# A Mamba-2 mixer with two gated MLPs on one core: state decays by transfers through memory, the mask copied by ScalarE, and another order in the chunk loop

## The chip, the core and the metric

One core of a Trainium2 chip runs the whole program. The metric is the device time of one execution in microseconds; the median over several executions is given, and the profile is of one of them. TensorE multiplies into PSUM (eight banks of 128 x 512 f32); VectorE, ScalarE and GpSimd do the elementwise work; SyncE issues the DMAs.

## What is computed

The input is `x`, 1024 tokens of 512 features. The reference, cut to what matters:

```
h   = x + mamba2(rmsnorm(x, ln1_w))
out = h + (silu(h2 @ gate.T) * (h2 @ up.T)) @ down.T      # h2 = rmsnorm(h, ln2_w)
x   = layernorm(x + out);  x = layernorm(x + ffn(x))

mamba2: z, xs, B, C, dt = split(x @ w_in.T)
  xs, B, C = silu(causal_conv4(...));  dt = softplus(dt + dt_bias)
  a = -exp(A_log) * dt;  cs = cumsum(a) within each chunk of 128 tokens, per head (4 heads)
  att = (C B^T) * exp(cs_q - cs_k) for k <= q, else 0
  Y = att (dt*X) + exp(cs_q) * (C . S_prev) + D*X
  S = exp(cs_last) * S_prev + sum_k exp(cs_last - cs_k) * B_k (dt*X)_k
  return (Y * silu(z)) @ w_out.T
```

There are eight chunks; the state S (128 x 128 per head) runs through them in order.

## The kernel before, in words

All engines run programs written out by hand, in the order in which their instructions stand; semaphores tie them together. Products with weights use three passes (`three`: high x high, high x low, low x high parts of f32), 512 columns each. `resid`, `act_hi` and `act_lo` hold tokens and their split transposes.

*First half.* TensorE projects tokens 0 to 511 through 11 tiles of `w_in` (`project(0, i)`: the step sizes `dt`, six convolution tiles, four `z` tiles). ScalarE empties the two banks (`leave`), VectorE does the convolution taps (`taps`), ScalarE the silu (`conv_silu`). The step sizes are transposed (`dt_t`), summed with their bias (`dt_bias_sum`), and `softplus` ends in `a_hl`, the high and low parts of `a`. SyncE loads weight pairs in a fixed order; ScalarE's `split_pair` rounds a pair to its high part, VectorE's `pair_rest` takes the rest, and for the first half's five pairs the rest is saved to memory (`save_rest`) and loaded again for the second half (`load_rest`).

*Chunk loop* (`for it in range(NCH)` on each engine). For chunk n:

- GpSimd's `tri_times_a(n)` makes `r_hl`, the triangle times `a`.
- TensorE's `scores(n)` puts into bank `B_D` a mask (a pass with `ident_r` and `never`, L612) and the strict sums of `a` (two passes, L615); into `B_E` the running sums in every row (two passes with `ones`, L621); into `B_S` the product of C and B (L625).
- ScalarE's `exps(n)` takes the exponential of `B_D` (`decay`, L946) and of `B_E` (`carry`, L949) and copies carry's last column (`carry_last`, L952).
- GpSimd's `decays(n)` makes `to_end` from `decay` and `ce` = `carry` times C. VectorE's `attention(n)` makes `att`. ScalarE's `scale_x(n)` makes `xs`.
- TensorE's `mix(n)` adds state times `ce` (eight products, L635) and `att` times X (L639) in `B_Y`, and the new state term in `B_ST` (L645). VectorE's `update_state(n)` does S.
- `y_gate`, `y_hi`, `y_rest` gate and split y; `out_proj(n)` follows in the next iteration; `hidden(n)` adds the residual; ScalarE's `square_hid` and GpSimd's `rms_of` give the second norm's factor, `h2_norm` applies it, `h2_t` transposes it, `h2_hi` and `h2_lo` split it. GpSimd also adds `hid` to `resid` there.

Between these steps the second half's projections are spread over iterations -1 to 2 (`BETWEEN`, `fill`, `leave_between`), the second half's taps over iterations 0 to 2, and `softplus(1)` stands at the end of iteration 1. From iteration 3 on an iteration has no projection. Both halves' step sizes pass through bank `B_D`, so `scores(2)` waits for `dt_sum` 5. h2's transposes stand two iterations behind their chunk, at the end of the iteration, in bank 0 for chunks 1 to 4.

Behind the loop come the first gated steps (`gate_up`, `down_step`) with the last chunks' remainders between them, and then the two MLPs in units, which the change doesn't touch.

## Time and profile before

| | us |
|---|---|
| median of 3 executions | 542.62 (542.45 to 543.53) |
| profiled execution | 542.38 |
| its span on the core | 540.7 |

| engine | busy, us | share of the span |
|---|---|---|
| TensorE products (PE) | 527.1 | 97% |
| TensorE weight loads (PEld) | 462.4 | 86% |
| VectorE (DVE) | 446.3 | 83% |
| ScalarE (ACT) | 331.1 | 61% |
| GpSimd (POOL) | 90.3 | 17% |

The page also follows the chain of work that ended last back to the start: 91% of the span lies on TensorE, 3% on VectorE, 2% is issue, 1% each DMA, GpSimd and ScalarE. The shares are means over a span of unlike stages: the mixer ends at about 145 us. The granted clock of TensorE was at its upper level (2.4 GHz) in every stretch of the mixer.

### The profile page before, as it was taken

The page shows a single profiled execution, that of the slowest core. Times are in us where ns is not written, and L with a number is a line of the kernel's source. Part 1 is how long each engine was busy: PE and PEld are TensorE (multiplying, and loading weights), DVE is VectorE, ACT ScalarE, POOL GpSimd, SP SyncE. Part 2 cuts the span into 40 slices and gives each one's busy share as a digit, 9 for nine tenths or more (in the row PEclk, how much of TensorE's full clock was granted, in tenths as well). Part 3 has the DMA queues.
Part 4 walks back from the last instruction along what each step waited for, and adds up shares of the span by engine and source line. Part 5 has one row for each costly group of instructions (what it writes and reads, how often), then busy time and mean ns, then how long its engine had stood idle before and what let it go on. Part 6 is the DMA issues. An engine that isn't in the chain of part 4 may idle for free.

```text
span 540.7 us, 8831 instructions
## 1 busy us (share of the span) xinstructions
PE 527.1 (97%) x3278; PEld 462.4 (86%) x3278; DVE 446.3 (83%) x664; ACT 331.1 (61%) x522; POOL 90.3 (17%) x138
## 2 busy tenths in 40 slices
PE   7998999999999999999999999999999999999995
PEld 6885677777778999999999999999999988999983
DVE  4995879877778989879887898889978999978765
ACT  6787757654745656555667655566576665576642
POOL 5305322574300000000050000000500000140003
PEclk9999999999999999999999999999999999999998
DMA  8545522100301433222233322223333224322602
GB/s 269 172 145 195 175 79 98 61 0 1 136 21 68 167 118 113 82 84 82 110 118 116 118 80 80 82 113 118 116 118 102 84 69 158 108 61 106 213 2 78
DMA packets 14298, 56.96 MB, mean 105 GB/s; under 512 B 1840, under 2 KB 1840, under 8 KB 11184
## 3 DMA queue, kind: packets, MB, share of 16 engines
q1 hardware_dynamic: 14256, 56.40, 30.1%
q8 instruction: 26, 0.43, 0.3%
q14 instruction: 16, 0.13, 0.1%
HBM read 51.67 MB, written 4.72 MB: 104 GB/s over the span
## 4 chain that ended last, share of the span: by engine, by line
PE 91%; DVE 3%; issue 2%; DMA 1%; POOL 1%; ACT 1%; SPq 0%; POOLq 0%; DVEq 0%; ACTq 0%
PE bank L519 28%; PE bank L521 28%; PE bank L520 27%; PE bank L526 2%; PE bank L635 1%; PE bank L639 1%; PE bank L625 1%; PE bank L645 1%; DMA resid<-in_x 1%; PE bank L621 1%; DMA pair_raw<-in_pairs 1%; PE bank L615 1%; DVE xbc L1315 0%; DVE att L1368 0%; DVE bn L1652 0%
## 5 line engine op out<-in xcount | busy, mean ns | idle before, releaser
L519 PE MATMUL bank<-t_hi,pair_hi 128*128 128x256 f32 x276 | 78.1, 283 | 1.6 <-issue 0.9
L521 PE MATMUL bank<-t_hi,pair_lo 128*128 128x256 f32 x276 | 77.4, 281 | 0.0
L520 PE MATMUL bank<-t_lo,pair_hi 128*128 128x256 f32 x276 | 77.3, 280 | 0.0
L519 PE MATMUL bank<-down_hi,g_hl 128*128 128x512 f32 x196 | 76.8, 392 | 0.1
L521 PE MATMUL bank<-down_hi,g_hl 128*128 128x512 f32 x196 | 76.7, 391 | 0.0
L520 PE MATMUL bank<-down_lo,g_hl 128*128 128x512 f32 x196 | 76.6, 391 | 0.0
L519 PE MATMUL bank<-act_hi,pair_hi 128*128 128x512 f32 (+1 forms) x204 | 73.0, 358 | 0.1
L521 PE MATMUL bank<-act_hi,pair_lo 128*128 128x512 f32 (+1 forms) x204 | 69.7, 342 | 0.0
L520 PE MATMUL bank<-act_lo,pair_hi 128*128 128x512 f32 (+1 forms) x204 | 69.5, 341 | 0.0
L1029 ACT ACTIVATE down_hi<-down_raw 128x1024 fp32r<-128x1024 f32 (+1 forms) x23 | 24.0, 1042 | 70.8 <-PE bank L521 70.8
L1516 DVE TENSOR_TENSOR pair_lo<-pair_raw,pair_hi 128x1024 fp32r<-128x1024 f32 x48 | 58.4, 1218 | 0.0
L474 POOL TENSOR_SCALAR rstd<-mv 128x1 f32<-128x1 f32 x12 | 5.3, 445 | 303.4 <-DVE mv L1654 302.6
L1104 ACT ACTIVATE pair_hi<-pair_raw 128x1024 fp32r<-128x1024 f32 x48 | 50.7, 1057 | 7.1 <-PE bank L521 6.6
L519 PEld LDWEIGHTS bank<-t_hi,pair_hi 128*128 128x128 f32 x276 | 51.9, 188 | 2.5 <-issue 1.3
L520 PEld LDWEIGHTS bank<-t_lo,pair_hi 128*128 128x128 f32 x276 | 52.0, 188 | 0.0
L521 PEld LDWEIGHTS bank<-t_hi,pair_lo 128*128 128x128 f32 x276 | 52.0, 188 | 0.0
L519 PE MATMUL bank<-act_hi,raw_hi 128*128 128x256 f32 x184 | 51.6, 280 | 0.0
L521 PE MATMUL bank<-act_hi,raw_lo 128*128 128x256 f32 x184 | 51.4, 279 | 0.0
L520 PE MATMUL bank<-act_lo,raw_hi 128*128 128x256 f32 x184 | 51.3, 279 | 0.0
L1464 DVE TENSOR_TENSOR down_lo<-down_raw,down_hi 128x1024 fp32r<-128x1024 f32 (+1 forms) x23 | 27.5, 1195 | 27.9 <-ACT down_hi L1029 27.9
L519 PEld LDWEIGHTS bank<-act_hi,pair_hi 128*128 128x128 f32 x204 | 38.4, 188 | 7.1 <-issue 2.2
L520 PEld LDWEIGHTS bank<-act_lo,pair_hi 128*128 128x128 f32 x204 | 38.4, 188 | 6.2 <-issue 1.2
(201 smaller groups left out, 1329.5 us busy)
## 6 DMA issues: line engine op xcount, KB each, us to landing
raw<-in_units SPq DMA_DIRECT2D x24, 1024.0 KB, 4.7
down_raw<-in_downs SPq DMA_DIRECT2D x22, 512.0 KB, 3.3
pair_raw<-in_pairs SPq DMA_DIRECT2D x14, 512.0 KB, 4.5
pair_rests<-pair_lo SPq DMA_DIRECT2D x5, 512.0 KB, 5.1
pair_lo<-pair_rests SPq DMA_DIRECT2D x5, 512.0 KB, 3.3
resid<-in_x SPq DMA_DIRECT2D x8, 256.0 KB, 5.3
down_raw<-in_firsts_w SPq DMA_DIRECT2D x8, 256.0 KB, 3.1
out<-resid SPq DMA_DIRECT2D x8, 256.0 KB, 3.0
```

The lines of the kernel that those rows point to most:

```text
L519: pe.matmul(dst, w_hi, m_hi, start=start, stop=False, skip_group_check=shared)
L520: pe.matmul(dst, w_hi, m_lo, start=False, stop=False, skip_group_check=shared)
L521: return pe.matmul(dst, w_lo, m_hi, start=False, stop=stop, skip_group_check=shared)
L526: last = pe.transpose(dst[:, k * P:(k + 1) * P], src[:, k * P:(k + 1) * P], ident[:, :])
L615: last = pe.matmul(B_D[:, :], strict[:, :], flat(r_hl[:, i, :, :]), start=False, stop=i == 1)
L621: last = pe.matmul(B_E[:, :], ones[:, :], flat(r_hl[:, i, :, :]), start=i == 0, stop=i == 1)
L625: pe.matmul(B_S[:, :], xbc[:, half, 1, tok], xbc[:, half, 2:CONV, tok], start=True, stop=True)\
L635: pe.matmul(B_Y[:, h * P:(h + 1) * P], state[:, h, :], ce[:, h, :], start=h == 0, stop=False, skip_group_check=True)
L1029: act.activation(down_of(u)[1], down_of(u)[0], ACT.Copy).then_inc(dhi, 1)
L1104: act.activation(pair_hi[:, part, :, :, :].rearrange("p j k f -> p (j k f)"), pair_raw[:, part, :, :, :].rearrange("p j k f -> p (j k f)") ...
L1464: dve.tensor_tensor(down_of(u)[2], down_of(u)[0], f32(down_of(u)[1]), ALU.subtract)\
L1516: dve.tensor_tensor(pair_lo[:, part, :, :, :].rearrange("p j k f -> p (j k f)"), pair_raw[:, part, :, :, :].rearrange("p j k f -> p (j k f)"),
```

## The change

- *State decays through memory.* The `ones` passes, the carry exponential and `carry_last` go. `running_sums(half)` makes, once per half, the running sums of `a` for 16 rows (4 chunks x 4 heads) in `B_E` with a triangle `tri_r`; ScalarE's `decays_from_start(half)` takes their exponential and writes it to a DRAM tensor (`scratch`); `load_carry(n)`, issued by ScalarE, reads one chunk's row of 2 KB into all 128 partitions of `carry`, which has two buffers now. Chunk 0 needs none, and its state update is a copy.
- *Mask by ScalarE.* The mask pass goes. ScalarE's `mask(n)` copies `never_f` into `B_D`, and the two strict passes accumulate on it. One pass early on (`bank_set`) prepares the bank.
- *Loop order.* `h2_t(n)` and what follows it move an iteration later (`RAMP` = 3) and to its front, in bank `B_E`; on VectorE `h2_lo` and `h2_norm` stand behind `update_state` and ahead of `y_rest`; on GpSimd `decays` is cut in `end_decays` and `state_decays`, and `hidden_moments` stands between them. Behind the loop `h2_t(5)` follows `gate_up(0, 0)`.
- *Second half's step sizes.* They pass through `B_E` (`steps_bank`), `scores(2)` doesn't wait for them, and `softplus(1)` stands ahead of `y_rest(1)`.
- *Pairs.* SyncE issues the load of pair 6 and a save ahead of `load_rest(5)`, and ScalarE splits pair 6 behind `bx_copy(1)` instead of ahead of `bx_copy(0)`.

The diff, cut to its core:

```diff
@@ SyncE @@
             for u in range(2, IN_PAIRS + 2):
                 load_pair(u, u % IN_PAIRS, u % 2)
                 save_rest(u - 2)
-                if u >= IN_PAIRS:
-                    load_rest(u)
+            load_rest(IN_PAIRS)
+            load_rest(IN_PAIRS + 1)
...
@@ GpSimd @@
+            def hidden_moments(n):
+                rms_of(1, NCH + n, hsq, n + 1)
+                pool.wait_ge(hid_rdy, n + 1)
+                pool.tensor_tensor(resid[:, n, :], resid[:, n, :], hid[:, :], ALU.add).then_inc(hx_rdy, 1)
...
             for it in range(NCH + 1):
+                if it < RAMP:
+                    tri_times_a(it + 2)
+                    end_decays(it + 1)
+                    state_decays(it + 1)
+                    if it == 1:
+                        hidden_moments(0)
+                    continue
+                if it + 1 < NCH:
+                    end_decays(it + 1)
                 if it + 2 < NCH:
                     tri_times_a(it + 2)
+                hidden_moments(it - 2)
                 if it + 1 < NCH:
-                    decays(it + 1)
+                    state_decays(it + 1)
...
@@ TensorE, scores @@
-                wait(pe, dec_exp, n)
-                if n == 2:
-                    pe.wait_ge(dt_sum, 5)
-                pe.matmul(B_D[:, :], ident_r[:, :], flat(never[:, :, :]), start=True, stop=False)
+                pe.wait_ge(mask_rdy, n + 1)
                 pe.wait_ge(r_rdy, n + 1)
                 for i in range(2):
-                    last = pe.matmul(B_D[:, :], strict[:, :], flat(r_hl[:, i, :, :]), start=False, stop=i == 1)
+                    last = pe.matmul(B_D[:, :], strict[:, :], flat(r_hl[:, i, :, :]), start=False, stop=i == 1,
+                                     skip_group_check=True)
                 last.then_inc(d_ps, 1)
-                wait(pe, car_exp, n)
-                for i in range(2):
-                    last = pe.matmul(B_E[:, :], ones[:, :], flat(r_hl[:, i, :, :]), start=i == 0, stop=i == 1)
-                last.then_inc(e_ps, 1)
+            def running_sums(half):
+                pe.wait_ge(soft, SOFT_STEPS * (half + 1))
...
+                for i in range(2):
+                    last = pe.matmul(B_E[0:CPH * H, 0:P], a_hl[:, half, i, :, :].rearrange("p c h -> p (c h)"), tri_r[:, :], start=i == 0, stop=i == 1)
+                last.then_inc(sums_ps, 1)
...
             for it in range(NCH):
                 if it + 1 < NCH:
                     scores(it + 1)
+                if it == 2:
+                    running_sums(1)
+                if it >= RAMP:
+                    h2_t(it - RAMP)
                 fill(it, 0)
...
-                if it >= 2:
-                    h2_t(it - 2)
...
             gate_up(0, 0)
+            h2_t(NCH - RAMP)
             out_proj(NCH - 1)
...
@@ ScalarE @@
+            def mask(n):
...
+                act.activation(heads(B_D), never_f[:, :].rearrange("p (a q) -> p a q", a=1).to_broadcast([P, H, P]),
+                               ACT.Copy).then_inc(mask_rdy, 1)
+            def decays_from_start(half):
+                act.wait_ge(sums_ps, half + 1)
+                wait(act, scratch_in, 16 * half)
+                act.activation(from_start[:, :], B_E[0:CPH * H, 0:P], ACT.Exp).then_inc(from_start_rdy, 1)
+                act.wait_ge(from_start_rdy, half + 1)
+                act.dma_start(scratch[half].rearrange("c (h q) -> (c h) q", h=H), from_start[:, :]).then_inc(scratch_in, 16)
+            def load_carry(n):
+                half, c = divmod(n, CPH)
+                act.wait_ge(scratch_in, 16 * (half + 1))
+                wait(act, ce_rdy, n - 2)
+                wait(act, st_rdy, n - 1)
+                act.dma_start(carry[:, n % 2, :, :].rearrange("p h q -> p (h q)"),
+                              scratch[half, c:c + 1].to_broadcast([P, H * P])).then_inc(carry_in[n % 2], 16)
             def exps(n):
...
-                act.wait_ge(e_ps, n + 1)
-                wait(act, ce_rdy, n)
-                act.activation(carry[:, :, :], heads(B_E), ACT.Exp).then_inc(car_pre, 1)
-                act.wait_ge(car_pre, n + 1)
-                wait(act, st_rdy, n - 1)
-                act.activation(carry_last[:, n % 2, :], carry[:, :, P - 1], ACT.Copy).then_inc(car_exp, 1)
+                if n + 1 < NCH:
+                    mask(n + 1)
...
             bx_copy(0)
             exps(0)
             leave_between(-1, 4)
+            decays_from_start(0)
             scale_x(0)
             bx_copy(1)
+            split_pair(0, IN_PAIRS + 1)
+            load_carry(1)
             for it in range(NCH):
                 if it + 1 < NCH:
                     exps(it + 1)
+                if it == 2:
+                    decays_from_start(1)
                 leave_between(it, 0)
+                if it >= RAMP:
+                    square_hid(it - 2)
+                    h2_hi(it - RAMP)
...
-                if it >= 2:
-                    h2_hi(it - 2)
                 if it + 2 < NCH:
                     bx_copy(it + 2)
+                    load_carry(it + 2)
...
@@ VectorE @@
                 y_gate(it)
                 if it + 1 < NCH:
                     update_state(it)
+                if it >= RAMP:
+                    h2_lo(it - RAMP)
+                    h2_norm(it - 2)
+                if it == 1:
+                    softplus(1)
                 y_rest(it)
```

## Rows read from the trace of the kernel before

**Rows 1.** Stretches (start:end, length; busy us and instructions by engine, granted clock, DMA):

```profile
core 0: us, PE busy (x) PEld busy (x) DVE busy (x) ACT busy (x) POOL busy (x), PEclk, DMA share, GB/s
106.82:114.87 8.05, 8.05 (x38) 5.83 (x38) 6.26 (x13) 4.00 (x11) 5.84 (x6) 1.00 0.00 0
...
62.30:144.75 82.45, 82.34 (x372) 61.82 (x372) 65.54 (x126) 52.26 (x113) 37.14 (x38) 1.00 0.19 65
```

**Rows 2.** Merged chain in order of time (start us, us, what), iterations 3 to 6:

```profile
99.24 0.47 PE bank L621 x2
...
100.56 0.89 PE bank L635 x8
...
122.04 0.44 PE bank L526 x4
...
123.86 0.86 PE bank L625 x2
124.72 1.12 PE bank L635 x8
```

**Rows 3.** Timeline of TensorE (start, us, line, operation, count, idle before and releaser):

```profile
49.49 0.50 PE L612 MATMUL bank<-never,ident_r 128*128 128x512 f32 x1 [1.41 <-ACT decay L946]
...
50.80 1.10 PE L625 MATMUL bank<-xbc 128*128 128x512 f32 x2
...
60.45 0.47 PE L612 MATMUL bank<-never,ident_r 128*128 128x512 f32 x1 [0.58 <-DVE dv L1328]
...
62.30 0.63 PE L519 MATMUL bank<-act_hi,pair_hi 128*128 128x512 f32 x1
...
143.99 0.66 PE L526 MATMUL bank<-ident,normed 128*128 128x128 f32 x4
```

**Rows 4.** Timeline of ScalarE ahead of 62.30 us:

```profile
46.19 1.06 ACT L879 ACTIVATE pair_hi<-pair_raw 128x1024 fp32r<-128x1024 f32 x1 [1.51 <-DMA pair_raw<-in_pairs]
...
47.54 1.28 ACT L946 ACT_TABLE_LOAD   x1
48.84 0.60 ACT L946 ACTIVATE decay<-bank 128x512 f32<-128x512 f32 x1
...
60.55 0.22 ACT L940 ACTIVATE dv<-dv 128x16 f32<-128x16 f32 x1 [3.20 <-DVE dv L1330]
...
61.39 0.77 ACT L930 ACTIVATE xbc<-bank,cols_b 128x512 f32<-128x512 f32 x1
```

**Rows 5.** Timeline of VectorE, iterations 4 and 5:

```profile
111.49 1.11 DVE L1368 SCALAR_TENSOR_TENSOR att<-bank,dt_c,decay 128x128 f32<-128x128 f32 x4
...
118.91 0.69 DVE L1304 TENSOR_TENSOR act_lo<-bank,act_hi 128x512 fp32r<-128x512 f32 x1 [1.76 <-ACT act_hi L985]
...
120.56 1.11 DVE L1368 SCALAR_TENSOR_TENSOR att<-bank,dt_c,decay 128x128 f32<-128x128 f32 x4
```

**Rows 6.** Groups by line and shape, ScalarE (busy us, mean ns | idle before):

```profile
L1038 ACT ACTIVATE bank<-bank 128x512 f32<-128x512 f32 x22 | 12.8, 582 | 12.7 <-PE bank L521 12.5
```

**Rows 7.** DMA issues (count, KB each, median us from issue to landing):

```profile
resid<-in_x SPq DMA_DIRECT2D x8, 256.0 KB, 5.3
...
ln_b<-in_ln SPq DMA_DIRECT2D x1, 256.0 KB, 5.0
...
cols_b<-in_cols SPq DMA_DIRECT2D x1, 25.0 KB, 2.4
rows_b<-in_rows SPq DMA_DIRECT2D x1, 6.0 KB, 5.1
```

**Rows 8.** Timeline of GpSimd, iteration 4 into 5:

```profile
108.95 0.19 POOL L413 TENSOR_SCALAR rms<-ssq 128x1 f32<-128x1 f32 x1 [4.22 <-ACT junk L892]
...
109.74 1.28 POOL L499 TENSOR_TENSOR resid<-resid,hid 128x512 f32<-128x512 f32 x1
110.97 2.35 POOL L440 TENSOR_TENSOR r_hl<-tri,a_hl 128x1024 fp32r<-128x1024 f32 x1
...
113.88 1.29 POOL L456 TENSOR_TENSOR ce<-carry,xbc 128x512 f32<-128x512 f32 x1
```

**Rows 9.** Timeline of SyncE's queue at 48 us (issue of a pair load):

```profile
48.02 0.43 SPq L294 DMA_DIRECT2D pair_raw<-in_pairs  x1
```

More of the change, by code:

```diff
@@ L67, with build @@
 ATANH = [1.0 / (2 * n + 1) for n in range(8)]
-def build(nc, rests, x, pairs, firsts_w, units, downs, cols, rows, ln2, out):
+def build(nc, rests, scratch, x, pairs, firsts_w, units, downs, cols, rows, ln2, out):
     ctx = ExitStack()
@@ L198, in x_bank, with steps_bank @@
             return [B_E, B_O, B_Y, B_ST][c] if c < CPH else [B_E, B_O][c % 2]
+        def steps_bank(half):
+            return B_E if half else B_D
         def h2_bank(n):
-            return bank[0] if 1 <= n < CPH + 1 else B_ST
+            return B_E if n < CPH + 1 else B_ST
         def raw_split(u, part):
@@ L576, in dt_t @@
                 pe.wait_ge(in_free, half * IN_COUNT + 1)
-                wait(pe, dec_exp, 2 * half)
+                if half:
+                    pe.wait_ge(from_start_rdy, 1)
                 for c in range(CPH):
-                    last = pe.transpose(B_D[:, c * P:c * P + 2 * H], dt_row[0:2 * H, c * P:(c + 1) * P],
+                    last = pe.transpose(steps_bank(half)[:, c * P:c * P + 2 * H], dt_row[0:2 * H, c * P:(c + 1) * P],
                                         ident[0:2 * H, 0:2 * H])
@@ L710, in _ @@
                     dt_t(0)
+                if i == 3:
+                    pe.wait_ge(ones_rdy, 2)
+                    pe.wait_ge(dt_sum, 2)
+                    pe.matmul(B_D[:, :], tri_r[:, :], act_hi[:, 0, 0, :], start=True, stop=True).then_inc(bank_set, 1)
                 if i % 2 and i < 8:
@@ L1167, in _ @@
                     dt_exps(0)
+                if i == 4:
+                    mask(0)
                 if IN_TILES[i] in (("z", 0), ("z", 1), ("z", 2)):
@@ L1211, in _ @@
                     split_down(0, 3, wo_hi[:, 3, :])
+            square_hid(NCH - 2)
+            h2_hi(NCH - RAMP)
             act.wait_ge(y_ps, NCH)
@@ L1325, in dt_bias_sum @@
                 v, e = dv[:, 0, :, :], dv[:, 1, :, :]
-                dve.tensor_tensor(v, heads(B_D)[:, :, 0:H], per_head(dtb_b[:, :]), ALU.add).then_inc(dt_sum, 1)
+                steps = heads(steps_bank(half))
+                dve.tensor_tensor(v, steps[:, :, 0:H], per_head(dtb_b[:, :]), ALU.add).then_inc(dt_sum, 1)
                 dve.wait_ge(dt_sum, 3 * half + 1)
-                dve.tensor_tensor(v, heads(B_D)[:, :, H:2 * H], v, ALU.add).then_inc(dt_sum, 1)
+                dve.tensor_tensor(v, steps[:, :, H:2 * H], v, ALU.add).then_inc(dt_sum, 1)
                 dve.wait_ge(dt_sum, 3 * half + 2)
@@ L1394, in update_state @@
                 dve.wait_ge(st_ps, n + 1)
[L1395 to L1396 removed]
+                if n == 0:
+                    dve.tensor_copy(state[:, :, :], heads(B_ST)).then_inc(st_rdy, 1)
+                    return
+                dve.wait_ge(carry_in[n % 2], 16 * ((n + 1) // 2))
+                dve.wait_ge(st_rdy, n)
                 for h in range(H):
                     last = dve.scalar_tensor_tensor(out=state[:, h, :], in0=state[:, h, :],
[L1399 removed]
+                                                    scalar=carry[:, n % 2, h, P - 1:P],
                                                     in1=B_ST[:, h * P:(h + 1) * P], op0=ALU.mult, op1=ALU.add)
@@ L1621, in _ @@
                     taps(1, 3)
-                    softplus(1)
                 tiles_rest(it, 1)
@@ L1670, in ln_lo @@
                     .then_inc(lt_lo, 1)
+            h2_lo(NCH - RAMP)
             h2_norm(NCH - 2)
```

111 lines of the change are left out of this document (53 added, 58 removed).

## Prediction, made before the changed kernel ran

> **What bounds the kernel now.** I read the page first. TensorE is busy for 97% of the span and the chain that ended last lies on it for 91%, so the first question is whether TensorE works or waits in the part that the change touches, the mixer stage (about 20 to 145 us; behind it the program is the same). The table of stretches answers it [rows 1]: from 62.30 to 144.75 us TensorE is busy for 82.34 of 82.45 us, and in one plain iteration (106.82 to 114.87) for all of its 8.05 us, with VectorE at 6.26, ScalarE at 4.00 and GpSimd at 5.84 us. Since a busy TensorE need not be at its peak, I then read the merged chain [rows 2]: each pass of 512 columns takes 0.23 us (0.47 for two), each full-precision product of 512 columns 0.86 us, and they stand edge to edge. There, a pass that goes shortens the stage by its 0.23 us.
>
> Ahead of 62.30 us it is different. TensorE's timeline has two gaps [rows 3]: 1.41 us at 49.49 (it waits for the first decays) and 0.58 us at 60.45 (for the second half's step sizes). The first comes from ScalarE's order [rows 4]: at 44.68 us (46.19 less the 1.51 it idled) it is free, but its next instruction splits a weight pair whose DMA has not landed; the copy of B and x (0.3, the time from 47.25 to 47.54), the table load of 1.28 us and the exponential of 0.60 us stand behind it, so the decays come at 49.44.
>
> VectorE's timeline shows what TensorE's hides [rows 5]: attention starts at 111.49 and again at 120.56, 9.07 us later, while TensorE's iteration takes 8.05. VectorE loses a microsecond an iteration because it waits 1.76 us for ScalarE's copy of the transposed norm, which waits for this iteration's `hidden`. TensorE lives on a lead and has used it up in iteration 6, where its state products take 1.12 us instead of 0.89 [rows 2].
>
> **The change part by part.**
>
> *Passes removed.* `scores` loses the mask pass (0.23) and the two `ones` passes (0.46): 0.69 us a chunk [rows 2], eight chunks. Five of them (3 to 7) lie in the full stretch: 5 x 0.69 = 3.45 us gained. Those of chunks 0 to 2 lie among waits and are counted with these. Added are one pass ahead of everything (`bank_set`, 0.23 us, in front of a wait for the taps that ends later anyway: nothing) and two passes of 128 columns per half. Nearest rows: 0.11 us for one of the eight state products (0.89 / 8), 0.23 for a pass of 512; twice, 0.2 to 0.5 us. I take 0.2, as the width is that of the first; half the pairs lie among waits, so 0.15 with the rest hidden.
>
> *The mask by ScalarE.* It replaces the exponential of the carry. A copy of 512 columns into a bank takes 0.58 us [rows 6], and an exponential of that width, as the one that goes, 0.60 [rows 4]. It stands between `exps(n)` and the passes of chunk n+1, and only chunk 1 is near: the decays of chunk 0 end at about 46.9 (below), the mask at 47.5, TensorE is back from the projection at about 47.4. That costs 0.1 us and is hidden by the wait for `att_mul`.
>
> *Pair 6 later and sooner.* ScalarE goes on at 44.68: copy 0.3, table 1.28, exponential 0.60 make 46.9 instead of 49.44. Attention's four multiplications (1.11 us [rows 5]) end at 48.15, and the score product of chunk 1 starts there instead of at 50.80 [rows 3]: 2.65 us gained.
>
> *The way through memory.* After `exps(0)` and the mask ScalarE copies the step row, takes the small exponential and issues the write at about 48.3. Then follow four scalings, a copy and the split of 1.06 us, to about 51.2, and then `load_carry(1)`, which waits for the write; `exps(1)`, the mask and the two copies that free the projection bank are queued behind it. The cover is therefore 2.9 us. No small write is in the trace. Nearest rows [rows 7]: a load of 25 KB landed in 2.4 us, one of 6 KB, issued behind large loads on the same queue, in 5.1. So between nothing and 2.2 us is lost. This write is alone on ScalarE's queue, but pair transfers of 512 KB are on their way at that time (one was issued at 48.02 [rows 9]); I take 3.2 us, nearer to the first row, and lose 0.3.
>
> The Trainium skill (DMA: Bandwidth & Descriptors, section Queues, rings and completion order) has each DMA engine take turns between queues packet by packet, so that a write on another queue would not stand behind the bulk; by that the loss is nothing and the sum 0.3 us better. No row of before shows it, as only SyncE's queue moves the kernel's data there.
>
> *Step sizes sooner.* `dt_bias_sum(1)` no longer shares the bank with the decays, so `scores(2)` doesn't wait for it and the 0.58 us goes. What is late next: the next projection waits for its bank, which ScalarE frees behind `dt_exps(1)`, and that waits for VectorE's attention, taps and the same sum (60.55, then 61.39 + 0.77 = 62.16 [rows 4], and TensorE starts at 62.30 [rows 3]). This chain hangs on `exps(1)` and moves with it, by 2.65 less 0.3. **So up to 62.30 the gain is about 2.4 us, not the 4 us that the passes and gaps add up to.** Softplus moves in iteration 1 ahead of `y_rest`, two taps and a `hidden`; what it holds up there, `y_rest(1)`, is used by the output projection an iteration later, and what it brings forward, chunk 4's masked sums, is ahead of scores at 98 us that wait for nothing now. I cost both at nothing; without that cover it is softplus' own length, some 4 us of small steps, less the lead of an iteration.
>
> *Loop order and transposes an iteration later.* Now `h2_hi(n)` has its transposes ready and stands early in ScalarE's iteration, and VectorE's 1.76 us wait goes. VectorE's own work (6.26 us in 8.05) has room in 7.36. This gives back the 0.23 us of iteration 6 and the like ahead of its scores, 0.3 together. But GpSimd's order turns too: in front of `ce`, for which `mix` waits, now stand the two small steps and the addition of `hidden_moments`. In iterations 5 and on it has slack: 2.35 for the masked sums, 0.6 for `to_end` (113.88 less 110.97 and 2.35), 0.8 for the small ones (108.95 to 109.74), 1.28 for the addition and 1.29 for `ce`, 6.3 us in all against 7.36 [rows 8]. At the turn into iteration 4 it has not. From the end of the last projection ScalarE does a z copy 0.6, a split 1.06, a copy 0.3, an issue 0.35 (between 0 and the 0.43 that one takes on SyncE [rows 9]), a table load 1.28 and the exponential 0.60: 4.2 us. GpSimd then takes its 6.3: `ce(4)` at 10.5. TensorE needs 0.22 for two transposes, 1.32 for scores (two passes and a product), 0.44 for four transposes of h2 [rows 2], 2.6 for the mix (0.89 and two products), 2.76 for the output projection (12 x 0.23), again 0.22, 1.32 and 0.44: 9.3. **A new wait of about 1.2 us ahead of `mix(4)`**, zero if GpSimd is not slowed by VectorE, 2 if more.
>
> *The tail.* `h2_t(5)` now follows `gate_up(0,0)`. Behind it stand two copies, `h2_lo(5)` and `h2_norm(6)`, some 3.1 us, and only the last output projection (2.76) covers them; then the first silu needs its table 1.28 us after `h2_hi(5)`. Where TensorE's four transposes at 143.99 already take 0.66 us [rows 3] instead of 0.44, I expect 0.3 to 1 more: 0.6.
>
> **Sum.** 2.4 + 3.45 + 0.3 - 0.15 - 1.2 - 0.6 = 4.2 us. The profiled execution took 542.38 us (span 540.7 and 1.7 around it), 0.24 under the median of 542.62. 542.38 - 4.2 = 538.2; with a bit of that offset **538.3 us**.
>
> **Rivals.**
> 1. *The write is queued behind the pair loads* (5.1 us, as the small load of rows 7): `exps(1)` is 2.2 us later instead of 0.3 and the bank with it: 538.3 + 1.9 = 540.2. For it: the pair traffic at 48 us. Against it: another queue, and the first row of the two.
> 2. *No new waits*: GpSimd and the tail keep up, 538.3 - 1.8 = 536.5. For it: GpSimd's plain iteration has a microsecond to spare; against it: the 4.2 us of ScalarE after the last projection are all rows.
> 3. *GpSimd doesn't catch up.* Every step of its 6.3 us waits for another engine's signal or shares the memory with VectorE, and if hand-overs bring the sum to 7.36, the wait of 1.2 repeats in iterations 5, 6 and 7: 538.3 + 3.6 = 541.9, within what can't be told from before.
> 4. *Slower: the carry rows arrive late.* Each `load_carry` spreads one row of 2 KB over 128 partitions, 256 KB, and is issued at the end of ScalarE's iteration, some 7 us ahead of the point where `ce` must begin. The row of the same shape, `ln_b`, took 5.0 us [rows 7]. If such a read, issued behind other waits, takes over 7 us, every chunk from 2 to 7 waits for the excess; from 8 us on the six of them cost more than the gain (4.2 + 1.1), at 9 us the kernel takes 538.3 + 12 = 550. Against it: 5.3 us is the median of the 256 KB loads even at the crowded start.
>
> **How the numbers follow.** About 0.2% (1.1 us) is what a measurement here can tell from no change. Forecast 0.47, rival 1 0.15, rival 2 0.17, rival 3 0.11, rival 4 0.10. Faster by over 0.2% (under 541.5) are the first three: 0.79; same 0.11; slower 0.10. The range reaches from rival 2, with the bound of the write (0.3) and a little more from the start, 535.8, to rival 3, 542.0.
>
> **What would show it.** Right: no gap at the second chunk's scores and that product starting near 48.2; the third projection tile of the second half starting near 59.9, still ended by ScalarE; iterations 5 and 6 at 7.36 us with VectorE's attention at the same period; one wait of about a microsecond for `ce` ahead of `mix(4)`. Wrong: ScalarE idle at `load_carry(1)` for over a microsecond; waits for `ce` in every iteration (rival 3, or 4 if GpSimd itself waits for a DMA); a tail whose gaps add to over a microsecond. The forecast falls if the part ahead of 62.30 hangs on something that I placed under cover, above all on VectorE, whose attention, taps and sum stand in that chain.

## The result and the profile after

| | before, us | changed, us | ratio (95% interval) |
|---|---|---|---|
| first comparison, 5 executions each | 543.43 (542.45 to 543.72) | 540.56 (538.38 to 540.74) | 0.9944 (0.9924 to 0.9963) |
| second comparison (run `g2_changed_again`) | 542.81 (542.12 to 543.95) | 540.10 (537.43 to 541.72) | 0.9948 (0.9927 to 0.9968) |

The change gains 2.9 and 2.7 us; 4.2 were forecast, and 540.56 lies inside the range of 535.8 to 542.0. The execution profiled first is the fastest of its five (538.38, span 536.6); the other four took 539.9 to 540.74. Run `g2_changed_again` is the same kernel, and its profiled execution (539.94, span 538.2) is of the common kind, so both are read here. This spread is itself part of the result: of the 38 executions of before in all five comparisons, 35 lie within 542.0 and 544.0.

The page of the changed kernel (engine, busy us, share of the span, instructions; then DMA queues with packets, MB and share; then DMA issues with KB each and median us to landing):

```profile
PE 519.9 (97%) x3259; PEld 457.2 (85%) x3259; DVE 442.5 (82%) x659; ACT 330.8 (62%) x516; POOL 87.5 (16%) x136
...
q1 hardware_dynamic: 14256, 56.40, 30.5%
q10 hardware_dynamic: 1072, 1.85, 1.2%
...
carry<-decays_of_state ACTq DMA_DIRECT2D x7, 256.0 KB, 3.2
...
decays_of_state<-from_start ACTq DMA_DIRECT2D x2, 8.0 KB, 2.9
```

TensorE is busy for 7.2 us less than before. About 4 of them show in the span of this execution; the rest went into waits. The new queue q10 is ScalarE's: two small writes and seven reads of 256 KB. The table of stretches of the changed kernel (columns as in [rows 1]) shows where the waits are:

```profile
62.30:144.75 82.45, 80.69 (x369) 60.87 (x368) 66.01 (x130) 53.66 (x112) 35.40 (x38) 1.00 0.26 87
112.51:119.85 7.34, 7.34 (x35) 5.22 (x34) 7.30 (x15) 4.89 (x12) 5.82 (x7) 1.00 0.13 36
```

Against [rows 1] a plain iteration is 7.34 instead of 8.05 us long and TensorE is still busy in all of it. VectorE, at 6.26 of 8.05 before, is now busy for 7.30 of 7.34: so over such an iteration it is level with TensorE. Over the long stretch TensorE idles 1.76 us where it idled 0.11.

TensorE's timeline of the changed kernel (columns as in [rows 3]), from the second chunk to the first down product:

```profile
47.76 0.38 PE L619 MATMUL bank<-ident,xbc 128*128 128x128 f32 x2
48.13 0.73 PE L637 MATMUL bank<-r_hl,strict 128*128 128x512 f32 x2
...
56.44 0.47 PE L543 MATMUL bank<-act_hi,pair_hi 128*128 128x512 f32 x1 [1.54 <-ACT xbc L963]
...
61.65 0.47 PE L543 MATMUL bank<-act_hi,pair_hi 128*128 128x512 f32 x1 [0.68 <-ACT xbc L963]
...
106.67 0.66 PE L550 MATMUL bank<-ident,normed 128*128 128x128 f32 x4 [1.27 <-DVE normed L1487]
...
148.21 0.48 PE L543 MATMUL bank<-down_hi,g_hl 128*128 128x512 f32 x1
```

The gap of 1.41 us at 49.49 [rows 3] has gone and so has the 0.58 at 60.45, but three others came: 1.54 and 0.68 us ahead of projection tiles, and 1.27 ahead of the norm's transposes in iteration 4. ScalarE's timeline of the changed kernel (as [rows 4]) explains the first two:

```profile
46.84 0.60 ACT L1006 ACTIVATE decay<-bank 128x512 f32<-128x512 f32 x1
...
48.77 0.35 ACTq L991 DMA_DIRECT2D decays_of_state<-from_start  x1
...
50.67 1.04 ACT L912 ACTIVATE pair_hi<-pair_raw 128x1024 fp32r<-128x1024 f32 x1
53.17 0.35 ACTq L999 DMA_DIRECT2D carry<-decays_of_state  x1
53.64 0.60 ACT L1006 ACTIVATE decay<-bank 128x512 f32<-128x512 f32 x1 [1.93 <-DMA decays_of_state<-from_start]
```

The write of 8 KB is issued at 48.77 and lands at 53.17, 4.4 us later. `load_carry(1)` waits for it, and ScalarE idles 1.93 us with `exps(1)` queued behind.

In the common execution (run `g2_changed_again`) the same write takes 5.6 us. Its ScalarE, its TensorE, and its stretches of one microsecond (columns: start:end, length, PE busy, granted clock, DMA share, GB/s):

```profile
54.65 0.60 ACT L1006 ACTIVATE decay<-bank 128x512 f32<-128x512 f32 x1 [3.16 <-DMA decays_of_state<-from_start]
```

```profile
57.44 0.77 PE L543 MATMUL bank<-act_hi,pair_hi 128*128 128x512 f32 x1 [2.78 <-ACT xbc L963]
58.01 0.63 PE L544 MATMUL bank<-act_lo,pair_hi 128*128 128x512 f32 x1
...
60.66 0.40 PE L545 MATMUL bank<-act_hi,pair_lo 128*128 128x512 f32 x1
...
63.44 0.47 PE L543 MATMUL bank<-act_hi,pair_hi 128*128 128x512 f32 x1
...
149.98 0.47 PE L543 MATMUL bank<-down_hi,g_hl 128*128 128x512 f32 x1
```

```profile
55.00:56.00 1.00, 0.00 (x0) 1.00 0.90 330
56.00:57.00 1.00, 0.00 (x0) 0.92 0.92 301
57.00:58.00 1.00, 0.56 (x1) 0.50 0.72 262
58.00:59.00 1.00, 1.00 (x4) 0.50 0.14 53
59.00:60.00 1.00, 1.00 (x4) 0.50 0.00 0
60.00:61.00 1.00, 1.00 (x5) 0.87 0.00 0
61.00:62.00 1.00, 1.00 (x7) 1.00 0.00 0
```

After TensorE has idled, its granted clock falls from 2.4 to 1.2 GHz (0.50) for some 3.5 us, and a product of 512 columns starts 0.43 us after the one before instead of 0.23. The twelve passes from 57.44 to `bx_t(2)` at 61.59 take 4.15 us; in the first profile, where the gap was 1.54 us and the clock stayed at 1.00, the same twelve from 56.44 to 59.26 take 2.82. So the longer wait cost 1.33 us more than itself on these passes. Not all of it reaches the third tile, as the first profile waits 0.68 us there and this one doesn't: the first profile's third tile follows the start of `exps(1)` by 8.01 us (53.64 to 61.65), and this one's by 8.79 (54.65 to 63.44), so the net price up to there is some 0.8 us by my estimate. The mean granted clock of a whole execution goes with its time: 0.998 at 538.38 us, 0.994 or 0.995 in the four others, and 0.997 at 537.43 us against 0.992 to 0.994 for the other five of the second comparison. That the unprofiled ones had this same fall is likely, since 9 of the 11 executions have the lower mean, but no trace shows it: a late first load can do the same at the start, as in run `e8_late_carry_and_moments` (its first transposes come at 45.72):

```profile
13.00:16.00 3.00, 3.00 (x16) 1.90 (x15) 1.81 (x2) 2.43 (x7) 2.41 (x3) 0.52 0.62 182
```

### The profile page after: what moved, and what is told of

The parts are those of the page before. It is cut to its first block, busy times and chain, and to the rows that moved or that the text cites. A ratio compares the mean times of both kernels' runs of the same rounds, so it can differ in the third digit from the quotient of the medians.

```text
span 536.6 us, 8791 instructions
## 1 busy us (share of the span) xinstructions
PE 519.9 (97%) x3259; PEld 457.2 (85%) x3259; DVE 442.5 (82%) x659; ACT 330.8 (62%) x516; POOL 87.5 (16%) x136
## 4 chain that ended last, share of the span: by engine, by line
PE 84%; DVE 6%; ACT 4%; issue 3%; DMA 2%; POOL 1%; ACTq 0%; SPq 0%; POOLq 0%; DVEq 0%
PE bank L543 26%; PE bank L545 26%; PE bank L544 26%; DVE xbc L1382 3%; PE bank L550 2%; PE bank L663 1%; PE bank L667 1%; DMA resid<-in_x 1%; DMA decays_of_state<-from_start 1%; PE bank L671 1%; ACT junk L925 1%; PE bank L642 0%; ACT L1006 0%; DVE pair_lo L1347 0%; ACT xbc L963 0%
## 5 line engine op out<-in xcount | busy, mean ns | idle before, releaser
L545 PEld LDWEIGHTS bank<-down_hi,g_hl 128*128 128x128 f32 x196 | 36.8, 188 | 7.9
```

What stands on the lines that cost most here:

```text
L545: return pe.matmul(dst, w_lo, m_hi, start=False, stop=stop, skip_group_check=shared)
```

## The experiments

All but `g2_changed_again` and `h1_before_again` are edits of the changed kernel. Three stretches of TensorE's timeline are compared: A, up to the third projection tile of the second half (62.30 us in before [rows 3]; 61.65 after, 63.44 in the common execution); B, from there to the first down product (148.21 after); C, from there to the end of the span.

| run | median, us | ratio (95%) | first write, us | A | B | C |
|---|---|---|---|---|---|---|
| before (profile) | | | | 62.30 | 88.74 | 389.66 |
| changed, first profile | 540.56 | 0.9944 (0.9924 to 0.9963) | 4.4 | 61.65 | 86.56 | 388.39 |
| `g2_changed_again` | 540.10 | 0.9948 (0.9927 to 0.9968) | 5.6 | 63.44 | 86.54 | 388.22 |
| `e1_carry_late` | 537.35 | 0.9891 (0.9867 to 0.9915) | 4.6 at most | 59.20 | 87.71 | 388.29 |
| `e2_write_alone` | 536.06 | 0.9867 (0.9839 to 0.9894) | 3.1 | 59.98 | 86.51 | 388.21 |
| `e3_old_order` | 538.97 | 0.9933 (0.9907 to 0.9959) | 5.7 | 63.80 | 87.92 | 388.38 |
| `e4_mask_on_tensor` | 539.92 | 0.9932 (0.9904 to 0.9959) | 5.7 | 62.77 | 87.27 | 388.16 |
| `f1_alone_old_order` | 537.23 | 0.9898 (0.9880 to 0.9917) | 1.4 | 59.49 | 87.85 | 388.36 |
| `f2_late_pair_as_before` | 539.86 | 0.9949 (0.9931 to 0.9968) | 1.6 at most | 63.35 | 86.54 | 388.21 |
| `f3_alone_softplus_late` | 545.12 | 1.0041 (1.0025 to 1.0058) | 1.4 | 61.02 | 94.83 | 388.65 |
| `f4_alone_moments_sooner` | 535.50 | 0.9868 (0.9849 to 0.9887) | 1.4 | 60.22 | 85.69 | 388.29 |
| `g1_all_three` | 537.22 | 0.9904 (0.9890 to 0.9918) | 3.1 at most | 59.15 | 87.90 | 388.35 |
| `e8_late_carry_and_moments` | 536.41 | 0.9879 (0.9865 to 0.9894) | 5.9 | 61.19 | 87.28 | 388.33 |
| `h1_before_again` | | | | 62.47 | 88.70 | 389.63 |

Ratios are against executions of before on the same chip in the same comparison; the medians of before alone lie between 542.58 and 543.43 in the comparisons with several executions, so medians of different comparisons are compared with care. A is counted from the start of the span, so it also holds how late the first loads land: TensorE's first transposes of the mixer come at 42.85 and 43.07 us in the two profiles of before, at 43.67 and 42.93 in those of the changed kernel, and at 42.92 to 45.72 in the others.

**Is it the write's landing, and why is it late?** In `e1_carry_late` the carry load stands behind the exponentials, so that they don't wait for the write. In `e2_write_alone` the write meets less traffic: SyncE holds its loads back.

```diff
# e1_carry_late
-            load_carry(1)
             for it in range(NCH):
...
                 leave_between(it, 0)
+                if it == 0:
+                    load_carry(1)
# e2_write_alone
             load_rest(IN_PAIRS)
+            sp.wait_ge(scratch_in, 16)
             load_rest(IN_PAIRS + 1)
```

> The changed kernel with one move: ScalarE issues the first carry load behind the two copies of projection tile 1 of iteration 0 instead of ahead of the second chunk's decays. In the changed kernel ScalarE idles 1.93 us there for the write to memory, and TensorE then idles 1.54 us (second tile) and 0.68 us (third tile). Theory A (the write's landing blocks ScalarE, and everything behind it is on the path): exps(1) starts near 51.8 instead of 53.6, the 1.54 us gap goes, the third tile starts near 59.8 instead of 61.65, and the first gated step (down_step, 148.2 in the changed kernel, 151.0 before) starts near 146.3; about 1.9 us less in all. Rival B (VectorE's attention, taps and sum set the third tile anyway): the first gap goes, but the third tile's grows, and the end moves by 0.5 us or less.

> The changed kernel, but SyncE holds the load of the saved rest for pair 6 and the pair load behind it until ScalarE's write of the decays has landed. Theory A (the write is slow, 4.4 us, because it shares the DMA engines with two transfers of 512 KB): it lands in 1.3 to 2.4 us as the second write does, ScalarE's idle 1.93 us goes and the end moves by up to 1.9 us, less what the held loads cost later. Rival B (the first write is slow by itself): it still takes about 4 us, ScalarE still idles, and nothing is gained.

Both are faster than the changed kernel, by about 3 and 4 us. In `e1` `exps(1)` starts right behind the split,

```profile
51.46 0.58 ACT L1006 ACTIVATE decay<-bank 128x512 f32<-128x512 f32 x1
```

and both projection gaps are gone although the write still takes up to 4.6 us: the wait at `load_carry(1)` is the cause. A new gap of 1.13 us at 89.71 keeps its first down product from the 146.3 that were expected (146.91). In `e2` the write takes 3.1 us, where 1.3 to 2.4 were expected, and in `f1`, `f3` and `f4`, which hold SyncE the same way, 1.4; in `g1`, which holds it too, 3.1 at most. ScalarE of `f4`:

```profile
48.96 0.35 ACTq L993 DMA_DIRECT2D decays_of_state<-from_start  x1
49.41 1.28 ACT L1025 ACTIVATE xs<-bx,to_end 128x128 f32<-128x128 f32 x4 [0.48 <-ACT from_start L991]
50.34 0.36 ACTq L1001 DMA_DIRECT2D carry<-decays_of_state  x1
50.60 0.36 ACT L1016 ACTIVATE bx<-bank 128x256 f32<-128x256 f32 x1
50.86 1.05 ACT L914 ACTIVATE pair_hi<-pair_raw 128x1024 fp32r<-128x1024 f32 x1
51.81 0.58 ACT L1008 ACTIVATE decay<-bank 128x512 f32<-128x512 f32 x1
```

The load leaves 1.4 us after the write, and the exponential follows the split without a wait. So the same 8 KB take 1.4 us (`f1`, `f3`, `f4`) or 3.1 (`e2`) with SyncE's loads held, and 4.4 to 5.9 while those are on their way: in `g2` 250 GB/s from 48 to 54 us and 277 from 54 to 57, in `e2` 8 and 17 GB/s in the two microseconds after the issue.

The DMA packets, the pieces that a transfer is cut into, tell where the time goes. The write is 16 packets of 512 bytes, which take about 0.03 us each. With the loads held, the first starts 0.85 us after the issue. In the changed kernel it starts at 3.07 us (2.98 in `g2`, 3.03 to 3.07 in `e1`, `e3`, `e4` and `e8`), and by then 956 to 988 KB of the 1024 of SyncE's two loads, issued 0.4 to 0.8 us ahead of the write, have started. In `f2` those loads are at their end when the write is issued: its first packet starts at 0.85, and it lands in 1.6 us at most. So some 2.2 us are time in which the small write stands behind the bulk, although it is on another queue.

The rest comes from one other packet of 16 KB, of a queue that loads instructions, which takes 0.95 us. In `e2` it starts 1.13 us after the write's issue and the write's last packet at 2.06, as that packet ends; `g1` has the same (1.10 and 2.03). In `f1` and `f3` the large packet comes behind all sixteen (1.26 and 1.32), and in `f4` there is none: these take 1.4 us. Beside the bulk it is alike: in `g2`, `e3`, `e4` and `e8` (5.6 to 5.9 us) the write's last packet, of its data or of its semaphore, starts as the large one ends, and in the first profile and `e1` (4.4 and 4.6) it starts before it. So the 1.2 us between the first profile and the common one lie in which of two packets came first. The traces don't name the DMA engine of a packet; that both are on the same one is read from the times.

**What is the loop's order worth?** `e3_old_order` puts h2, its square and GpSimd's steps back where they were; `f1_alone_old_order` does it on top of `e2`.

```diff
-                if it >= RAMP:
-                    h2_t(it - RAMP)
                 fill(it, 0)
...
                 fill(it, 4)
+                if it >= 2:
+                    h2_t(it - 2)
```

(The same turn on ScalarE, VectorE and GpSimd.)

> The changed kernel with the loop order of before for the second norm: transposes at the end of the iteration and two iterations behind, h2_lo at the end and h2_norm at the start on VectorE, square and copies at the end on ScalarE, and GpSimd's moments behind the state decays. Passes stay removed. Theory A (the new order is what lets the removed passes count): VectorE's cycle is about 9 us as before, its lead of about 3 us is used up by iteration 5, TensorE waits, and the first gated step starts 2 to 4 us later than 148.2. Rival B (the order is worth nothing, the removed passes are all): 147.5 to 148.5, as the 1.27 us wait ahead of the second transposes also goes.

> The kernel of e2 (bulk loads held until the write has landed, so that the write is off the path) with the loop order of before for the second norm, as in e3. Compared with e2, whose first gated step started at 146.5 us. In e3 the write landed after 5.7 us and hid what the order does. Theory A (VectorE's cycle of about 9 us eats its lead and TensorE waits in iterations 5 to 7): 147.5 to 150. Rival B (the order is worth nothing once the passes are gone): 146 to 147, since the 1.28 us wait ahead of the second transposes goes with it.

`e3` could not be read by its time: its write took 5.7 us and moved stretch A. `f1` settles it: stretch B is 87.85 us against 86.51 in `e2`, 1.34 longer, and the medians differ by 1.17 (in two comparisons). VectorE's timeline of `f1`:

```profile
107.85 1.12 DVE L1425 SCALAR_TENSOR_TENSOR att<-bank,dt_c,decay 128x128 f32<-128x128 f32 x4
...
115.26 0.69 DVE L1360 TENSOR_TENSOR act_lo<-bank,act_hi 128x512 fp32r<-128x512 f32 x1 [1.76 <-ACT act_hi L1033]
...
116.89 1.11 DVE L1425 SCALAR_TENSOR_TENSOR att<-bank,dt_c,decay 128x128 f32<-128x128 f32 x4
```

The cycle is 9.04 us, near the 9.07 of [rows 5], and TensorE now waits three times (0.59 to 0.62 us), twice for VectorE's state and once for GpSimd's masked sums. Without the new order most of the removed passes would have been lost to VectorE.

**The mask.** `e4_mask_on_tensor` gives the mask back to TensorE as a pass.

```diff
+                pe.matmul(B_D[:, :], ident_r[:, :], flat(never[:, :, :]), start=True, stop=False)
...
-                if n + 1 < NCH:
-                    mask(n + 1)
```

> The changed kernel with the mask put into the bank by TensorE's pass again, not by ScalarE's copy; everything else stays. Theory A (in the full stretch a pass costs its 0.23 us): chunks 3 to 7 cost 1.15 us, the early ones up to 0.5, the first gated step starts at 149.3 to 149.9. Rival B (ScalarE's copy of 0.6 us an iteration holds up its queue as much as the pass holds up TensorE): no difference, 147.9 to 148.5.

A plain iteration is 7.60 instead of 7.34 us, and stretch B 0.73 longer than in `g2`. That is less than five passes (1.15), as the wait ahead of the norm's transposes shrinks from 1.29 to 0.85 us. The median, 539.92, tells nothing of it, since the landing of the write moves it by more. One pass is worth its 0.23 to 0.26 us in a full iteration, as [rows 2] has it.

**Pair 6.** `f2_late_pair_as_before` puts the split and SyncE's order back, on top of `e1`.

```diff
-                if i and i % 2 == 0 and n != IN_COUNT - 1:
+                if i and i % 2 == 0:
                     split_pair(0, half * IN_PAIRS + i // 2 + 1)
```

> The kernel of e1 (first carry load later) with pair 6 as before: ScalarE splits it ahead of the copy of B and x, and SyncE issues its load behind the load of the saved rest. Compared with e1, where the score product of chunk 1 starts near 48.6 and the first gated step at 146.9. Theory A (this edit alone moves the first decays, and all behind them): decays end near 49.4 instead of 47.3, the product starts near 51, the first gated step at 149 to 149.6. Rival B (later waits absorb it): less than 0.7 us later at the first gated step.

2.5 us slower than `e1` (539.86 against 537.35, in two comparisons; 3.1 by the ratios). Stretch A is 4.15 us longer, part of which stretch B gets back, as `e1` loses 1.2 there. TensorE waits 0.55 and 2.04 us for ScalarE, and its clock falls here too:

```profile
50.00:51.00 1.00, 0.39 (x2) 0.30 (x2) 0.99 (x4) 1.00 (x3) 0.20 (x1) 0.99 1.01 385
51.00:52.00 1.00, 1.00 (x3) 0.50 (x2) 0.97 (x3) 0.52 (x3) 0.32 (x1) 0.50 0.91 369
```

So not all of the 4.15 is pair 6's own wait.

**The early softplus.** `f3_alone_softplus_late` moves it, on top of `e2`, behind the last of iteration 1's taps.

```diff
-                if it == 1:
-                    softplus(1)
                 y_rest(it)
...
                     taps(1, 3)
+                    softplus(1)
```

> The kernel of e2 with the second half's softplus back at the end of iteration 1 on VectorE (behind two taps and hidden). Compared with e2 (146.5). Theory A (the running sums of the second half stand in TensorE's queue right behind the scores of chunk 3, near 74.5 us, and need softplus, which would end near 80): TensorE waits 4 to 5.5 us there and the first gated step starts at 150 to 152. Rival B (the prediction's: nothing on the path waits for it, softplus sooner costs and brings nothing): 146.2 to 147.

9 us slower than `e2`, 0.41% slower than before; the expectation had a wait of 4 to 5.5 us and missed. TensorE of `f3`:

```profile
82.62 0.40 PE L654 MATMUL bank<-tri_r,a_hl 128*16 128x128 f32 x2 [6.19 <-DVE a_hl L1425]
```

`running_sums(1)` stands in TensorE's queue in iteration 2, and everything behind it waits 6.19 us for the end of softplus (82.39 us on VectorE). The clock is at 0.50 from 81 us, within this wait, to 87. Stretch B is 8.32 us longer than in `e2`; most of the rest lies at the start, where the first transposes come 1.2 us later.

**The wait ahead of `mix(4)`.** `f4_alone_moments_sooner` makes chunk 1's square and moments in iteration 2, on top of `e2`, so that GpSimd has two small steps and one addition less in iteration 4.

```diff
-                hidden_moments(it - 2)
+                if it > RAMP:
+                    hidden_moments(it - 2)
```

> The kernel of e2 with chunk 1's square on ScalarE and its moments and addition on GpSimd in iteration 2, where both idle, instead of behind the late decays of iteration 3. Compared with e2 (1.28 us wait of TensorE ahead of the second transposes of h2, first gated step 146.5). Theory A (the wait comes from GpSimd's queue: masked sums, moments, addition, state decays behind late exponentials): the wait goes, 145.0 to 145.4. Rival B (VectorE's own queue, late with attention, sets h2_norm(1), or the state decays take its place): a wait of 0.5 us or more stays, 145.8 to 146.6.

The wait shrinks from 1.28 to 0.46 us and stretch B by 0.82. Neither expectation is met whole: the first down product comes at 145.91, not by 145.4, since the first transposes are 0.57 us later than in `e2`. The median of 535.50 is the lowest here, but the ratios of `f4` and `e2` (0.9868 and 0.9867) don't tell the two apart: the gain is shown by the stretch, not by the whole time. Who held it up is in VectorE's timelines, of the changed kernel and then of `f4`:

```profile
104.47 0.68 DVE L1371 TENSOR_TENSOR act_lo<-bank,act_hi 128x512 fp32r<-128x512 f32 x1
105.07 1.55 DVE L1487 SCALAR_TENSOR_TENSOR normed<-hid,rms,ln_b 128x512 f32<-128x512 f32 x1
```

```profile
103.61 0.73 DVE L1492 SCALAR_TENSOR_TENSOR normed<-hid,rms,ln_b 128x512 f32<-128x512 f32 x1
```

and in GpSimd's of the changed kernel:

```profile
103.56 1.28 POOL L504 TENSOR_TENSOR resid<-resid,hid 128x512 f32<-128x512 f32 x1
104.80 1.27 POOL L470 TENSOR_TENSOR ce<-carry,xbc 128x512 f32<-128x512 f32 x1
```

`h2_norm(1)` takes 1.55 us beside `ce` and 0.73 in `f4`, and 0.82 us is also what the wait lost. TensorE waits for it at the transposes. `ce` ends at 106.07. TensorE could have begun the transposes at 105.40 (106.67 less 1.27) and the mix 0.49 us later at 105.89, so `ce` by itself would have cost 0.2.

**All together.** `g1_all_three` joins the held loads, the late carry load and the sooner moments.

> The changed kernel with three small steps together: SyncE holds the last input weights' loads until the small write has landed, ScalarE issues the first carry load behind the exponentials of chunk 1, and chunk 1's square and moments are made in iteration 2. Theory A (with the loads held, the write is no longer waited for, so the later carry load adds nothing): within 0.5 us of the version with hold and moments that took 535.5 us; mixer stage ends (first down product of the second half) within 0.3 us of that one relative to the first transposes. Theory B (carry load itself still costs something ahead of the exponentials): 0.3 to 0.5 us less, 535.1 or below.

> The changed kernel as it is, once more, beside the two others. Its executions lay between 538.4 and 540.7. If the landing of the first small write is what moves it from execution to execution, this profiled execution shows ScalarE idle ahead of the exponentials of chunk 1 by the write's landing less some 3.5 us (1.93 us at a landing of 4.4), and its span moves with that idle time, up to 1.3 us; if not, idle time and span do not go together. Median near 540 us either way.

`g1` misses both expectations: 537.22, 1.7 us above `f4` (2.0 by the ratios, whose intervals don't meet). Stretch A is 1.07 us shorter, but B is 2.21 longer, and a new gap of 1.56 stands at 90.43. VectorE and GpSimd of `g1` show where it begins:

```profile
61.43 4.87 DVE L1388 SCALAR_TENSOR_TENSOR xbc<-cin,cols_b,xbc 128x512 f32<-128x512 f32 x3
```

```profile
59.66 1.30 POOL L471 TENSOR_TENSOR ce<-carry,xbc 128x512 f32<-128x512 f32 x1 [7.37 <-DMA carry<-decays_of_state]
60.91 2.36 POOL L447 TENSOR_TENSOR r_hl<-tri,a_hl 128x1024 fp32r<-128x1024 f32 x1
```

In `e2` the same taps are

```profile
62.05 2.32 DVE L1383 SCALAR_TENSOR_TENSOR xbc<-cin,cols_b,xbc 128x512 f32<-128x512 f32 x3
```

The late load lets `ce(1)` start 1.2 us later than in `e2` (58.45), so GpSimd's masked sums and the steps behind them run beside VectorE's three taps, which take 4.87 us instead of 2.32. Attention of chunk 2 is 1.95 us later (67.44 against 65.49). That this is what comes out at 90 us is argued and not tested by an edit of its own: `e1` and `e8`, which also load late, have a gap there too (1.13 and 1.27 us), `f2`, which does as well but is later all along, has none, and neither has any run with the early load. So the late load cures one wait and seems to make another, which leaves `e2` and `f4`, with the hold and the early load, the fastest. Without the hold the late load is worth having: `e8_late_carry_and_moments`, `e1` with the sooner moments, took 536.41.

> The changed kernel with the carry load behind the exponentials and chunk 1's moments in iteration 2, no hold on SyncE. Theory A (the late carry load takes the first write's landing off the path, the moments take 0.8 us of the wait ahead of mix(4)): 537.35 - 0.8 = 536.5 us. Theory B (the wait ahead of mix(4) is set by h2_norm alone and is hidden by the write's lateness here): no better than 537.3.

It is 0.9 us under `e1`, as theory A has it, though in another comparison and with intervals that overlap. Stretch B is only 0.43 shorter, as the gap at 91.83 is 0.14 longer there, and its profiled execution is the slowest of its four.

`g2` bears its expectation out in direction: idle time 3.16 at a landing of 5.6, and a span 1.6 us longer, although its first transposes came 0.74 us sooner. In both profiles the idle time is the landing less 2.5 us; the 3.5 of the expectation don't fit its own pair of figures.

**The end of the program.** `h1_before_again` is before, unchanged, for a second profile.

> The kernel before, once more, for one profile. From the first down product to the end of the span it took 389.66 us in the profiled execution of before, and 388.2 to 388.65 us in the ten profiled executions of the changed kernel and its variants. Theory A (the 1.1 to 1.4 us behind the mixer belong to the change): again 389.4 us or more, and a span near 540.7. Theory B (that profile was an outlier): 388.2 to 388.7 us, and the whole gain lies in the mixer stage.

```profile
151.17 0.47 PE L519 MATMUL bank<-down_hi,g_hl 128*128 128x512 f32 x1
```

540.8 less 151.17 are 389.63 us, within 0.03 of the first profile, while all twelve profiles with the change, whatever else they alter, have 388.16 to 388.65. So 1.0 to 1.5 us of the gain lie behind the mixer, where the change touches nothing. TensorE has no new gap there. The 2612 products from there on are the same in both, and the difference grows through them: between before and the first profile of the changed kernel it is 0.65 us at the middle and 1.25 at the end, and between the two profiles of before 0.01. A product of 512 columns for the down weights (`bank<-down_lo,g_hl`, 196 of them) takes a mean of 391 ns in before and 390 after. The cause stays open.

## Why the prediction was right and where it was wrong

The sum by stretches, in the common execution (`g2`) and the first one:

| | forecast | common | first |
|---|---|---|---|
| A, up to 62.30 | 2.4 gained | 1.14 lost | 0.65 gained |
| B, to the first down product | 1.8 gained | 2.20 gained | 2.18 gained |
| C, behind the mixer | 0 | 1.44 gained | 1.27 gained |
| sum | 4.2 | 2.5 | 4.1 |

The medians' 2.9 and 2.7 agree with the common column. The first profile's closeness to the forecast is luck: A is 1.75 us short of it, and B and C, the latter in no term of the sum, give 1.65 back.

*The way through memory: the step that failed.* The write was to land in 3.2 us and cost 0.3. It took 4.4 to 5.9 with the loads on their way, ScalarE idled 1.93 to 3.20, and this was rival 1, to which the text gave 0.15; its 5.1 us from [rows 7] were a good size. Its price was still too small. It would have left stretch A half a microsecond ahead of before, and in `g2` A is 1.14 behind: the write lands at 54.1 and not at 53.4, which is 0.7, and the clock, which no term of the sum held, took some 0.8 more. That rival 1's 540.2 is so near both medians is luck in part, as the 1.44 us behind the mixer make up for this. I had weighed "another queue" above the pair loads on their way [rows 9]; the traffic was what counted. The rule quoted from the Trainium skill (DMA: Bandwidth & Descriptors, Queues, rings and completion order) was taken to mean that the write wouldn't stand behind the bulk, with a loss of nothing. The traces don't agree: the write's first packet starts some 2.2 us later with 1 MB of loads ahead of it on the other queue. The same page (Latency and other measured facts) says that a DMA's fixed cost grows with the load on memory, and the traces agree in direction, 1.4 or 3.1 us without traffic and 4.4 to 5.9 with it, but most of that difference is the wait ahead of the first packet.

*Pair 6.* Right in kind. The decays end at 47.44 and the score product starts at 48.80 (48.57 in `g2`), not 46.9 and 48.15. No step was left out: ScalarE's queue reached this point late, by 0.57 us (0.33 in `g2`), as VectorE's taps ahead of it already began at 40.05 (39.80) where they began at 39.47 before. 2.0 to 2.2 us gained instead of 2.65.

*Step sizes sooner.* The gap of 0.58 went, as said. The third tile comes at 61.65 or 63.44 instead of 59.9. In the first profile it waits for ScalarE, as said; in `g2` it doesn't wait, as TensorE itself is late. With the write out of the way it comes at 59.2 to 60.2 in `e1`, `e2`, `f1`, `f4` and `g1`, so this chain was read rightly. "I cost both at nothing" was right for the change as it is, and wrong in its reason: "scores at 98 us that wait for nothing now" overlooked that `running_sums(1)` is moved sooner in TensorE's queue too. Without the early softplus it is 9 us, not the 4 that I put down.

*Passes removed and loop order.* The plain iteration is 7.34 us, 0.71 less than 8.05, as the passes say. But the two are not the separate terms of 3.45 and 0.3: with the old order stretch B gains only 0.9 (88.74 to 87.85), with the new one 2.2. The order brings 1.34 of those 2.2 us, for with VectorE's cycle of 9.07 us [rows 5] TensorE's lead runs out. I had read that cycle and priced it at 0.3.

*The wait ahead of `mix(4)`.* 1.27 us where 1.2 were forecast, but not for `ce`: it is `h2_norm(1)` on VectorE, slowed by GpSimd. My sum of GpSimd's steps found the right place and time by way of the wrong waiter: `ce` alone would have cost 0.2. The page SBUF — State Buffer of the Trainium skill (Who interferes with whom) has a VectorE instruction with two SBUF inputs contend with GpSimd's reads, and one with a single SBUF input not; the trace agrees: `normed` (two inputs of 512 columns in SBUF) 1.55 instead of 0.73 us, `act_lo<-bank,act_hi` (one of them in PSUM) 0.68 beside the same GpSimd steps.

*The tail.* One gap, 0.47 us at 142.0 for the first silu: 0.6 was forecast.

*The mask* costs ScalarE 0.60 a chunk and TensorE nothing that the traces show. *Bank_set* may have cost some tenths at the start (first transposes at 43.67 in one profile, 42.93 in the other, 42.85 and 43.07 before); loads that land differently move the start as much, and I can't tell them apart.

*Rivals 3 and 4.* Neither came. GpSimd catches up in iteration 5, and the carry rows land in 3.2 us (median), with 5.6 at most in the changed kernel and 6.8 in any run (`g1`), under the 7 us from which they would decide.

## What to carry to other kernels

A small transfer that another engine's queue waits for is to be priced by the bulk already issued at that moment, not by its size or its queue: hold the bulk back for it, or put the waiting instruction behind the work that the critical engine needs. Ask of every wait on TensorE whether it is long enough to lower its clock, as the work behind the wait is then dearer too. And of passes taken off TensorE only those count that the next engine's cycle leaves room for: put that cycle beside the new one before adding the passes up.

## What the runs showed of the hardware

- TensorE's granted clock fell to 1.2 GHz during or within 1.5 us behind single idle gaps of 2.78 us (`g2`), 2.79 (`e3`), 2.09 (`e4`), 2.04 after one of 0.55 (`f2`), and 6.19 (`f3`), and stayed at 2.4 GHz around those of 1.56 (`g1`), 1.54 (after) and 1.41 (before). In `g2` the twelve passes behind the gap took 1.33 us longer for it. The Trainium skill (TensorE: Matmul & The Clock Gate, What's actually happening) has the clock halved after idle time and released by work; the granted clock of 0.50 agrees.
- One write of 8 KB took 1.4 or 3.1 us from issue to landing with the bulk loads held, and 4.4 to 5.9 beside them. Its first packet started 0.85 us after the issue without bulk, and 3.0 with 1 MB issued on the other queue just before.
- One packet of 16 KB that loads instructions took 0.95 us; where it came ahead of the write's last packet (3.1 and 5.6 to 5.9 us) the write took over a microsecond more than where it didn't (1.4, and 4.4 and 4.6).
- A DMA issue occupies ScalarE for 0.35 us.
- Three taps on VectorE took 2.32 us in `e2` and 4.87 beside GpSimd's masked sums and the steps behind them (`g1`).
- The same products behind the mixer took 1.0 to 1.5 us less in all twelve profiles with the change than in both of before, with no gap to show for it.
